# Score blocks on the diagonal computed from their diagonal tiles on, in an eight-core attention and feed-forward kernel

### Which function is being tuned?

```python
xn = _layernorm(x, axis=-1)                      # x: 8 x 4096 x 1024
f = xn @ W + b
e = jnp.einsum('bsd,btd->bst', f, f)
e = e + distance_bias(S)[None, :, :]             # clip(|s - t|, 0, 10) * 0.01
a = jax.nn.softmax(e, axis=-1)
out = jnp.einsum('bst,btd->bsd', a, f)
x = x + out + _L0_ffn_ref(xn, ...)
# layer 1: layernorm, an attention by cumulative sums, a tree-shaped feed-forward
```

### What was edited?

Of a block on the diagonal (a == q) row group r is computed, copied and biased only from column 128 r on, so the six 128 x 128 tiles below the diagonal tiles are not computed. Their part in the row maxima comes from column maxima of the tiles above, so column maxima are now kept for diagonal blocks too and turned for all eight chunks. Their weights come from the tiles above, exponentiated with the row bias (`weigh_d`), turned by TensorE (`turn_d`, six transposes) and copied by VectorE over what the plain exponential wrote there (`keep_d`). The diagonal block is now the first of the plain ones. The diff, with renamed counters and repeated places left out:

```diff
     turned = [(t, True) for t in range(s + 1, NCH)]
-    plain = [(t, False) for t in range(s + 1)]
+    plain = [(t, False) for t in [s] + list(range(s))]
     out = []
     while turned or plain:
         if len(turned) >= len(plain):
...
-def _n_turned(s):
-    return sum(NCH - 1 - r for r in range(s))
+def _diag(s):
+
+    return FILL[s].index((s, False))
+
+
+def _unit(s, pos):
+
+
+    n = sum(2 * (NCH - 1 - r) + 1 for r in range(s))
+    for p in range(pos):
+        n += 2 if FILL[s][p][1] else int(p == _diag(s))
+    return n
+
+
+def _slot(s, pos):
+
+    return sum(NCH - r for r in range(s)) + sum(FILL[s][p][1] or p == _diag(s) for p in range(pos))
+
+
+SLOT_UNITS = [_unit(s, p) + (2 if FILL[s][p][1] else 1) for s in range(NCH) for p in range(NCH)
+              if FILL[s][p][1] or p == _diag(s)]
+N_UNITS = SLOT_UNITS[-1]
...
         lo = (4 * a + r) * 128 - 9 - 512 * b
-        c0, c1 = max(lo, 0), min(lo + 146, 512)
+        c0, c1 = max(lo, 128 * r if a == b else 0), min(lo + 146, 512)
...
         gpsimd.memset(rm[:], -3.0e38).then_inc(gp_0, 1)
+        gpsimd.memset(cm[:, 0:512], -3.0e38).then_inc(gp_0, 1)
+        gpsimd.memset(est[:, 0:2048], 0.0).then_inc(gp_0, 1)
         gpsimd.memset(onesf[:], 1.0).then_inc(gp_0, 1)
...
             a = aT[s % 2][:, t * 2048:(t + 1) * 2048]
             gpsimd.wait_ge(act_x, g + 1)
+            if pos == _diag(s):
+                gpsimd.wait_ge(dve_te, _unit(s, pos) + 1)
             if first and s >= 2:
                 gpsimd.wait_ge(pe_z, s - 1)
...
-                    if q == NCH - 1:
-                        for pos in range(8):
-                            if 2 * a + h == min((13 + 3 * pos) // 2, 15) and not FILL[0][pos][1]:
-                                total(0, pos)
...
             order = [(1.0, 3, 0)]
+            if s == 0:
+                total(0, 7)
             for pos in range(8):
                 if s + 1 < NCH and not FILL[s + 1][pos][1]:
-                    order.append((3 * pos + 7.5, 0, pos))
+                    order.append((3 * pos + (9.7 if pos == _diag(s + 1) else 7.5), 0, pos))
...
         def turn_cm(q):
-            if q == 1:
+            if q == 0:
                 tensor.wait_ge(ld_c, 16 * N_C)
-            tensor.wait_ge(dve_cm, _sb(0, q))
+            tensor.wait_ge(dve_cm, _sb(0, q + 1))
...
-        def turn_a(s, pos, h):
-
-            ri = _n_turned(s) + sum(FILL[s][p][1] for p in range(pos))
-            u = 2 * ri + h
-            if h == 0:
-                tensor.wait_ge(act_x, 8 * s + pos + 1)
+        def free_tx(u):
             if u >= 2:
                 tensor.wait_ge(dve_te, u - 1)
             else:
-                tensor.wait_ge(dve_ct, 6)
+                tensor.wait_ge(dve_ct, NCH - 1)
+
+        def turn_a(s, pos, h):
...
+        def turn_d(s):
+
+            u = _unit(s, _diag(s))
+            a0 = (_slot(s, _diag(s)) % 2) * 2048
+            tensor.wait_ge(act_d, s + 1)
+            free_tx(u)
+            dst = ptx[u % 2].bitcast(BF16)
+            for b in range(1, 4):
+                for r in range(b):
+                    o = LOW[b] + r * 128
+                    c = a0 + r * 512 + b * 128
+                    ins = tensor.transpose(dst[:, o:o + 128], a16[:, c:c + 128], ident[:])
...
                     tensor.wait_ge(act_fe, u - 3)
+                    c = 128 * r if a == q else 0
                     for k in range(NKT):
-                        ins = tensor.matmul(bank(u), fC[:, a * 4096 + k * 512 + r * 128:a * 4096 + k * 512 + (r + 1) * 128],
-                                            fC[:, q * 4096 + k * 512:q * 4096 + (k + 1) * 512],
+                        ins = tensor.matmul(bank(u)[:, c:512], fC[:, a * 4096 + k * 512 + r * 128:a * 4096 + k * 512 + (r + 1) * 128],
+                                            fC[:, q * 4096 + k * 512 + c:q * 4096 + (k + 1) * 512],
                                             start=(k == 0), stop=(k == NKT - 1))
                     ins.then_inc(pe_e, 1)
...
-                    if n == 2 and q >= 2:
+                    if n == 2 and q >= 1:
                         turn_cm(q - 1)
...
                         if FILL[s][pos][1]:
-                            ri = _n_turned(s) + sum(FILL[s][p][1] for p in range(pos))
-                            tensor.wait_ge(dve_te, 2 * ri + 2)
+                            tensor.wait_ge(dve_te, _unit(s, pos) + 2)
+                        elif pos == _diag(s):
+                            tensor.wait_ge(dve_te, _unit(s, pos) + 1)
...
-                    if seg == 1 and s == 0:
-                        tensor.wait_ge(dve_te, 2 * _n_turned(1))
+                    if seg == 0 and s == 0:
+                        turn_d(0)
+                    if seg == 2 and s == 0:
+                        tensor.wait_ge(dve_te, _unit(1, 0))
                         turn_cm(7)
...
                         for nxt in range(8):
+                            if nxt == _diag(s + 1) and seg == 6 + 3 * nxt:
+                                turn_d(s + 1)
                             for h in range(2):
                                 if FILL[s + 1][nxt][1] and seg == 6 + 3 * nxt + h:
                                     if s == 0 and nxt == 0 and h == 0:
-                                        tensor.wait_ge(dve_ct, 7)
+                                        tensor.wait_ge(dve_ct, NCH)
...
+            if n < 2:
+                scalar.wait_ge(gp_0, 4)
             o = (n % 4) * 1024 + (r % 2) * 512
-            scalar.copy(out=est[:, o:o + 512], in_=bank(use_e(e, q))).then_inc(act_fe, 1)
+            c = 128 * r if a == q else 0
+            scalar.copy(out=est[:, o + c:o + 512], in_=bank(use_e(e, q))[:, c:512]).then_inc(act_fe, 1)
...
+        def weigh_d(s):
+
+            pos = _diag(s)
+            g = 8 * s + pos
+            a0 = (_slot(s, pos) % 2) * 2048
+            scalar.wait_ge(ld_e[g % 3], 16 * (g // 3 + 1))
+            scalar.wait_ge(dve_nm, s + 1)
+            free_a16(s, pos)
+            for r in range(3):
+                c0, c1 = r * 512 + (r + 1) * 128, (r + 1) * 512
+                ins = scalar.activation(out=a16[:, a0 + c0:a0 + c1], in_=ein[g % 3][:, c0:c1], func=AF.Exp,
+                                        bias=nm[:, 4 * s + r:4 * s + r + 1])
+            ins.then_inc(act_d, 1)
+
...
+                        if n == 29:
+                            weigh_d(0)
...
             for pos in range(8):
+                if pos == max(_diag(s) - 1, 0):
+                    weigh_d(s)
                 weigh(s, pos)
...
-            vector.tensor_reduce(out=rm[:].rearrange("p (s c) -> p s c", c=9)[:, sb:sb + 2, q],
-                                 in_=e.rearrange("p (s t) -> p s t", s=2), op=ALU.max, axis=AX.X).then_inc(dve_mx, 1)
+                vector.tensor_reduce(out=rows_[:, sb:sb + 2, q], in_=e.rearrange("p (s t) -> p s t", s=2), op=ALU.max,
+                                     axis=AX.X).then_inc(dve_mx, 1)
+            else:
+                for i in range(2):
+                    r = 2 * h + i
+                    if r < 3:
+                        vector.wait_ge(dve_1, n_1[0])
+                        lo = 128 * (r + 1)
+                        vector.tensor_max(out=c[:, lo:512], in0=c[:, lo:512], in1=e[:, i * 512 + lo:(i + 1) * 512]).then_inc(dve_1, 1)
+                        n_1[0] += 1
+                if h == 1:
+                    vector.wait_ge(dve_1, n_1[0])
+                    vector.engine_nop().then_inc(dve_cm, 1)
+                for i in range(2):
+                    r = 2 * h + i
+                    ins = vector.tensor_reduce(out=rows_[:, sb + i:sb + i + 1, q], in_=e[:, i * 512 + 128 * r:(i + 1) * 512].unsqueeze(1),
+                                               op=ALU.max, axis=AX.X)
+                ins.then_inc(dve_mx, 1)
...
+            if pos == _diag(s):
+                vector.wait_ge(act_d, s + 1)
             e = ein[g % 3][:].rearrange("p (b t) -> p b t", b=4)
             m = mrow[:, (s % 2) * 512:(s % 2 + 1) * 512].unsqueeze(1).to_broadcast([128, 4, 512])
             vector.tensor_add(out=e, in0=e, in1=m).then_inc(dve_sub, 1)
...
+        def keep_d(s):
+            u = _unit(s, _diag(s))
+            vector.wait_ge(act_x, 8 * s + _diag(s) + 1)
+            vector.wait_ge(pe_t, u + 1)
+            for b in range(1, 4):
+                o = s * 2048 + b * 512
+                ins = vector.tensor_copy(out=aT[s % 2][:, o:o + 128 * b], in_=ptx[u % 2].bitcast(BF16)[:, LOW[b]:LOW[b] + 128 * b])
+            ins.then_inc(dve_te, 1)
...
         spread(1)
         for s in range(NCH):
             if s == 0:
+                keep_d(0)
                 keep_cm(7)
                 shift(7)
...
+            if s + 1 < NCH:
+                order.append((3 * _diag(s + 1) + 8.7, 4, 0))
             for _, kind, n in sorted(order):
-                if kind == 3:
+                if kind == 4:
+                    keep_d(s + 1)
+                elif kind == 3:
```

(73 more changed lines are left out.)

### What does the profiler show before the change?

The page is one execution under the profiler, slowest core; times in us unless marked ns, Lnnn a source line. Parts: engine busy times, 40 slices in busy tenths (PEclk is TensorE's granted clock), DMA queues, the critical chain, the costliest instruction groups (busy, mean ns, idle before and its releaser), DMA issues.

```text
span 2534.8 us, 33774 instructions; the slowest of 8 cores (2527.2 to 2534.8 us)
## 1 busy us (share of the span) xinstructions
PE 2477.1 (98%) x12292; PEld 1170.6 (46%) x12496; DVE 1221.8 (48%) x1407; ACT 740.0 (29%) x1084; POOL 467.3 (18%) x527
## 2 busy tenths in 40 slices
PE   8999998999999899999999999999999999999998
PEld 5554444544444444444444444444444444444443
DVE  5656657334445338134333121120377975676562
ACT  3455455432222227303251322314021122112210
POOL 0111112345678920000000000000011210121100
PEclk9999999999999999999999999999999999999999
DMA  8789869777787875322217121111732012202210
GB/s 218 176 205 203 181 177 265 223 218 218 226 226 210 238 163 107 68 87 56 68 50 149 31 70 46 54 51 50 134 79 83 34 59 75 84 25 67 75 67 34
DMA packets 132130, 307.38 MB, mean 121 GB/s; under 512 B 41728, under 2 KB 70784, under 8 KB 122752
## 3 DMA queue, kind: packets, MB, share of 16 engines
q1 hardware_dynamic: 93376, 189.33, 24.1%
q0 software_dynamic: 36288, 111.68, 20.1%
q10 hardware_dynamic: 2304, 4.20, 0.6%
HBM read 235.97 MB, written 109.05 MB: 136 GB/s over the span
## 4 chain that ended last, share of the span: by engine, by line
PE 86%; DMA 3%; POOL 3%; issue 3%; DVE 2%; ACT 2%; DVEq 0%; ACTq 0%; SPq 0%; POOLq 0%
PE ff_po L1201 17%; PE ff_ph L1183 17%; PE at_fe L577 12%; PE fg_ps L1552 8%; PE at_fe L542 8%; PE fg_po L1570 4%; PE fg_pm L1570 4%; PE at_fe L528 4%; PE fg_ps L1528 3%; PE fg_pm L1577 2%; PE fg_po L1577 2%; DMA e_h<-at_est 1%; POOL at_zp L359 1%; PE fg_pm L1565 1%; DMA at_xt<-x 1%
## 5 line engine op out<-in xcount | busy, mean ns | idle before, releaser
L577 PE MATMUL at_fe<-at_fT,at_aT 128*128 128x512 bf16 x1999 | 449.6, 381 | 6.6 <-DVE at_xr L855 4.1
L1201 PE MATMUL ff_po<-ff_sw,ff_hC 128*128 128x512 fp8e4 x2048 | 447.2, 379 | 0.3 <-ACT ff_sw L1236 0.3
L1183 PE MATMUL ff_ph<-ff_xc,ff_sw 128*128 128x512 bf16 x2002 | 440.7, 379 | 6.2 <-ACT ff_hC L1244 3.8
L1183 PEld LDWEIGHTS ff_ph<-ff_xc,ff_sw 128*128 128x128 fp8e4 x2048 | 199.7, 98 | 245.4 <-issue 6.5
L577 PEld LDWEIGHTS at_fe<-at_fT,at_aT 128*128 128x128 bf16 x2048 | 199.2, 98 | 238.8 <-issue 12.3
L1201 PEld LDWEIGHTS ff_po<-ff_sw,ff_hC 128*128 128x128 bf16 x2048 | 199.3, 98 | 236.9 <-issue 1.4
L1244 ACT ACTIVATE ff_hC<-ff_ph,ff_b,at_a 128x512 bf16<-128x512 f32 x256 | 198.3, 777 | 262.5 <-PE ff_ph L1183 262.2
L542 PE MATMUL at_fe<-at_fC 128*128 128x512 bf16 x1121 | 257.0, 382 | 4.2 <-ACT at_fC L689 1.0
L1552 PE MATMUL fg_ps<-fg_xn,fg_win 128*128 128x512 bf16 x1000 | 230.6, 381 | 1.4
L1637 ACT ACTIVATE fg_acts<-fg_ps,fg_binc 128x512 bf16<-128x512 f32 x128 | 86.7, 687 | 450.0 <-DVE fg_dec L1721 443.0
L542 PEld LDWEIGHTS at_fe<-at_fC 128*128 128x128 bf16 x1152 | 111.2, 98 | 129.8 <-issue 7.8
(11 more groups left out here) (150 smaller groups left out, 2506.2 us busy)
## 6 DMA issues: line engine op xcount, KB each, us to landing
at_ein<-e_h SPq DMA_DIRECT2D x64, 1024.0 KB, 8.6
e_h<-at_est POOLq DMA_DIRECT2D x72, 512.0 KB, 9.4
at_xt<-x SPq DMA_DIRECT2D x32, 512.0 KB, 8.0
at_xr<-x POOLq DMA_DIRECT2D x32, 512.0 KB, 9.1
x1p_h<-at_xr POOLq DMA_DIRECT2D x32, 512.0 KB, 6.5
ff_xo<-x1p_h SPq DMA_DIRECT2D x32, 512.0 KB, 4.9
x_h<-ff_xo SPq DMA_DIRECT2D x32, 512.0 KB, 2.9
fg_xo<-x_h SPq DMA_DIRECT2D x32, 512.0 KB, 6.2
```

The source lines that it names most:

```text
L577: ins = tensor.matmul(pfe[i % 2][:, n * 512:(n + 1) * 512], aT[s % 2][:, t * 2048 + b * 512 + r * 128:t * 2048 + b * 512 + (r + 1) * 128], ...
L1183: ins = tensor.matmul(ph[r % 2][:], sw1[:, o:o + 128], xc[:, (1 - q % 2) * 4096 + k * 512:(1 - q % 2) * 4096 + (k + 1) * 512], start=(k == ...
L1201: ins = tensor.matmul(po[i % 2][:, n * 512:(n + 1) * 512], hC(q)[:, j * 512 + s * 128:j * 512 + (s + 1) * 128], sw2[:, j * 1024 + n * 512: ...
```

### How long did it take before?

| what | before |
|---|---|
| median of three runs | 2533.13 us |
| the profiled execution, its own time | 2536.35 us |
| its span (slowest core) | 2534.8 us |
| spans of the eight cores | 2527.2 to 2534.8 us |
| TensorE matmuls busy | 2477.1 us, 98% |
| VectorE busy | 1221.8 us, 48% |
| ScalarE busy | 740.0 us, 29% |
| GpSimd busy | 467.3 us, 18% |
| TensorE's granted clock, slowest core | 0.995 |

### Did it help?

The edit hardly moved the run time (-0.23%).

The changed kernel takes 2528.72 us, the median of 20 runs, against 2534.32 us for the kernel before beside it: a ratio of 0.9977 with an interval of 0.9970 to 0.9984, some 5.8 us less.

A forecast was written before the change was run, and what follows sets the result against it. TensorE, busy 98% of the span, was taken as the bound: 19.7 us saved less 3.7 and 0.6 added leaves 15.4; less 1.4, 2.3, 5 and 1 gives 5.7 us, put at 7: 2526 us, range 2518 to 2534.

The forecast's parts named there:

- The gain: Attention scoring, diagonal blocks: three of four row groups get narrower matmuls, saving 2.5 us a block, 19.7 us in all eight.
- The transposes: Added on TensorE for the diagonal blocks: 48 transposes of 0.077 us each, costing 3.7 us.
- The last block's first savings: Seam between scoring and weighting: they only lengthen TensorE's wait for VectorE's copy of weights, losing 1.4 us.
- The turn of the last maxima: At the seam: it now waits for VectorE's copy of the diagonal's turned tiles, after the exponential, costing 2.3 us.
- GpSimd's first total behind the row store: Last but one chunk of weighting: GpSimd idles until row store and new copy, ends later; 5 us of TensorE waiting.
- Scores needed one place earlier in the order of blocks: Weighting: loads of scores are needed one place earlier, costing 1 us.
- The strongest way to the other side: Diagonal's first exponentials wait for loads; with VectorE's and GpSimd's delays 3 us in each of seven chunks: 2539 us; slower 0.13.

### Why was the prediction right?

The forecast was 2526 us, 7 us less than before, from a sum of 5.7 us; 5.8 us less was measured. Two things were right: the size of the gain, and that GpSimd's order would eat some 5 us of it. The smaller terms were off in both directions and cancelled, and the order's cost came by another way than the one forecast, so the closeness of the sum is in good part luck.

- **Main cause.** The narrower score matmuls of the diagonal blocks gain 19 us, and weighting gives 14.3 us of it back: 6.6 us by the order of work on GpSimd, 6.9 us by the added turned weights (their transposes, a wait at the seam between scoring and weighting, and a slot for them), and 0.9 us by neither, most of it in the weighting of chunk 0, with its cause open. With the full width put back alone the kernel took 2548.5 us instead of 2528.7. With the turned weights left out it took about 2522.5 us, and with GpSimd's total then moved ahead of the row store it took 2514.2 us.
- **The gain, said to be 19.7 us for the eight blocks.** Right: the scoring of chunks 2 to 6 got 2.3 to 2.4 us shorter each (chunk 2: 23.66 to 21.26 us), that of chunk 0 2.6 us, that of chunk 1, with an extra turn of maxima in it, 2.0 us, and the start of weighting moved by 19.3 us, from 436.7 to 417.4 us.
- **The transposes, said to be 3.7 us.** Too much. The price of 0.077 us was busy time divided by count over groups of eight, whose last overlaps what comes next. The six new ones start at 417.53 us and the next matmul at 417.86: 0.055 us each, 2.6 us in all. The weighting of chunk 4, in which TensorE waited for nothing on core 0 in either kernel, grew by 0.33 us. The Trainium skill, in "TensorE: Matmul & The Clock Gate", section "Wait — 56ns, not 53.3ns?", states 55.6 ns from start to start for 128 columns at the full clock; this trace agrees.
- **The last block's first savings, said to lengthen a wait for VectorE's copy and so to lose 1.4 us.** Right in mechanism. On core 0 that wait grew from 3.7 to 5.4 us, and from the start of the third of the block's four row groups to the transposes behind the wait 7.3 us pass on every core in both kernels: the third group's saving is lost. That the last chunk's scoring nevertheless gave more than the others, 78.8 to 74.7 us (78.1 us with the full width put back), has other reasons. The fourth group ran at 1.2 GHz for most or all of its time in both kernels, so that 384 columns less were worth 2.3 us there, nearly a whole block's saving at 2.4 GHz; the rest lies ahead of the diagonal block, where kernels with the same scoring differ too (the stage took 74.6 to 75.7 us in them).
- **The turn of the last maxima, said to wait 2.3 us for VectorE's copy.** The mechanism was right, the size was 1.2 us on core 0, and 0.4 to 1.6 us on the eight cores.
- **GpSimd's first total behind the row store, said to make GpSimd idle and end later, so that TensorE waits 5 us more.** The cause was right and the size near, 6.6 us, but the path was wrong. The wait that was to grow, that of chunk 7's row sums for GpSimd's last total, stayed at 2.4 us. The cost came one stage earlier. While chunk 5 is weighted, GpSimd idled 6.3 us with the total still undone, where before it had done it ahead of that idle time; its addition for VectorE's row then came 4.1 us later, VectorE's next diagonal matrix with it, and TensorE waited 3.7 us for that matrix at the start of chunk 6's weighting, instead of 1.2. With the turned weights left out, moving the total back ahead of the store took that wait to 1.1 us and the stage of chunk 6 from 64.9 to 60.0 us, and two others down by 1.0 and 0.8 us. Part of it is the clock, which the sum had left out: on core 0 it was granted at 1.2 GHz for 6.8 us, from 1.3 us before the end of the wait on, where the kernel before had no such stretch; in the mean of the cores this cost 1.6 us.
- **Scores needed one place earlier in the order of blocks, said to cost 1 us by their loads.** The place was right, the cause was not the loads, and the cost was larger. The diagonal's tiles take a slot of the two-slot buffer of weights to be turned; ScalarE waited 9.2 us for TensorE to free it, with the next block's exponentials behind, and TensorE then waited 1.0 us for those in the weighting of chunk 0 and again in that of chunk 1, where before it had not waited on this core. The weighting of chunk 1 took 62.95 us, and 61.50 without the turned weights; 0.33 us of this is transposes.
- **Missing.** Faster scoring asks for its stores sooner: the projection of chunk 5 grew from 15.20 to 16.25 us and that of chunk 6 from 15.23 to 15.77 us, and on core 6 TensorE waited 5.2 us there for ScalarE, which had waited for stores. With the full width put back they were 15.20 and 15.36 us. That this is what the narrow matmuls cost is not shown: with the same narrow scoring but without the turned weights and with GpSimd's total early they were 15.11 and 15.49 us, so it comes and goes.

The strongest way to the other side, 3 us in each of seven chunks, did not come: only the weighting of chunks 0 and 6 grew by over 3 us, and those of 2, 4 and 7 by 0.2 to 0.4 us.

### What carries over to other kernels?

An engine that is 19% busy over the span can be without slack in one stage, so look at its timeline there before placing an item that waits ahead of its queue: here one number in an order was worth 7 us, measured in a kernel without the turned weights, more than the whole change gained. Then follow the delay to the wait that it ends in, which can lie in the next stage: the longest idle stretch that is seen is not always the one that costs. Moving the diagonal block behind the others in the last two chunks kept all the work and took the kernel from 2528.7 to 2523.5 us. Work taken from the engine that sets the time can be counted by starts in the timeline and comes back nearly in full (19.3 us here), but not where that engine already waits for another, as in the last block. What is added costs more than its own duration where it takes a slot or a place in a queue: the turned weights' transposes were 2.6 us of the 6.9 us that they cost in weighting.

### What did the runs show of the hardware?

A wait of TensorE could cost more than itself. On core 0 the stage of chunk 6 had 3.7 us of waiting for VectorE, and from 791.99 us, still in that wait, the granted clock was at 1.2 GHz for 6.8 us; the stretch from the matmul behind the wait to the row sums took 14.0 us (793.29 to 807.32 us), and 11.3 us in the kernel before (804.88 to 816.17 us), for the same matmuls. It did not do so every time: the wait was 3.7 us on all eight cores, and on two of them (1 and 4) no such stretch followed and the matmuls took 11.3 us. In the kernel before, with 1.0 to 1.2 us of waiting at that place, the clock stayed up on all eight.

GpSimd's additions get longer when VectorE adds two operands from SBUF at the same time: one of 512 columns took 1.26 us by itself and 3.13 us (from 821.57 us) while VectorE's addition ran, from 820.43 to 823.57 us. The Trainium skill, "SBUF — State Buffer", section "Who interferes with whom", says that GpSimd has only the port pair that it shares with VectorE, that the pair is an exclusive lock, and that a VectorE instruction with two SBUF inputs contends with a GpSimd instruction that reads SBUF. This trace agrees: 1.26 us after VectorE's end is 824.83 us, and the addition ended at 824.70 us. VectorE's addition was held up in turn. It took 3.14 us, and 2.3 us at 809.50 and 813.50 us, when no addition of GpSimd was under way at its start; GpSimd's addition that was under way this time ended at 821.43 us, and 2.3 us after that is 823.7 us.
